# Attention and expert stages in one block, the last batch without work for a next one, its end between the first shared tiles

## The edit

Attention and experts are emitted into one block. Buffers of the expert stage lie over those of attention, each with a wait for its last reader. The loop covers 7 batches; the last is written out: no context and latents for a next batch, no k, v, q in its last two pairs, no scores beyond the end. In those pairs the shared expert's weights (loaded before) are split. The tail is cut into pieces that stand between steps of the first two shared tiles. GpSimd makes the low parts of the first two shared tiles (one before) and then scatters; ranking stands beside the second tile (the first before), the tile table beside the third.

```diff
-def attend(nc, sh, x, ...):
+def attention(nc, sh, es, mem, x, ...):
+    OWN = [(0, "k", 0), (1, "k", 1), (2, "v", 0), (4, "v", 1), (6, "q", 0)]
+    PLAN = [sorted(OWN + EXTRA.get(p, [])) for p in range(PAIRS)]
+    PLAN_LAST = [sorted((OWN if p < PAIRS - 2 else []) + [u for u in EXTRA.get(p, []) if u[1] in "yt"]) for p in range(PAIRS)]
...
-            with eng.Fori(0, B) as b:
+        with eng.Fori(0, LAST) as b:
                 for p in range(PAIRS):
                     slot(b, p)
+        for p in range(PAIRS):
+            slot(LAST, p)
...
+                if last(b) and p == PAIRS - 2 and j >= 4:
+                    split_weights(act, j // 2 - 2)
+                if last(b) and p == PAIRS - 1:
+                    split_weights(act, 2 + j // 2)
...
     def gpsimd(pool, tail):
-            for f in range(FT + 2):
-                pool.wait_ge(s_hhi, f + 1)
-                pool.tensor_tensor(hid_split[f % 4][:, 1], hid[f % 2][:], hid_split[f % 4][:, 0].bitcast(F32),
+        for s in range(2 * FT + 2):
+            pool.wait_ge(s_hhi, s + 1)
+            pool.tensor_tensor(hid_split[s % 4][:, 1], hid[s % 2][:], hid_split[s % 4][:, 0].bitcast(F32),
                                    ALU.subtract).then_inc(s_hlo, 1)
+            if s == 2:
+                constants()
+            if s == 6:
+                tail["last_rstd"]()
+
+        tail["zeroed"]()
+        for name in ("scores", "den", "o", "proj", "out", "xn", "lg"):
+            pool.wait_ge(*done[name])
             for b in range(STAGES):
                 pool.dma_start(stage[b][:, :, 0:D], xn_d[b].rearrange("(p t) d -> p t d", p=P)).then_inc(s_stage[b], 16)
             pool.wait_ge(s_idx, 1)
...
     def tensor(pe, tail):
+        tail["sums"]()
+        pe.wait_ge(*done["exp"])
             pe.wait_ge(s_wlo, FT // 2)
             pe.wait_ge(s_part[0], 16)
...
                     up_product(t, f)
                     down_product(t, f - 2)
-                    if t.batch == 0 and f == 6:
+                if t.batch == 0 and f == 3:
+                    tail["out"]()
+                if t.batch == 0 and f == 7:
+                    tail["rows"]()
+                if t.batch == 1 and f == 2:
+                    tail["route"]()
+                if t.batch == 1 and f == 6:
                         rank_rows()
...
     def scalar(act, tail):
                     hidden(s, f)
+                if t.batch == 0 and f == 6:
+                    tail["norm"]()
+                if t.batch == 0 and f == 7:
+                    tail["rows"]()
+                if t.batch == 1 and f == 2:
+                    tail["logits"]()
+                if t.batch == 1 and f == 3:
+                    act.wait_ge(s_maxed, 1)
+                    act.activation(probs, probs, ACT.Exp).then_inc(s_re, 1)
...
     def vector(v, tail):
+        tail["sums"]()
+        tail["out"]()
+        tail["rows"]()
+        shared_sum(shared(0))
...
+        shared_sum(shared(1))
...
             def body(t, n, m):
+            if isinstance(t.T, int) and t.T in (0, 1):
+                return
+            if t.batch == 2:
+                v.wait_ge(s_hlo, 2 * FT + 2)
+            for f in range(2, t.steps + (2 if n is not None else 0)):
                     hidden(t.c0 + f, f)
+                if t.batch == 2 and f - 2 < 5:
+                    tables(f - 2)
```

More of the change, by code:

```diff
@@ new lines, in attention, with last, plan, plan_before @@
+    BATCH_USES = sum(len(u) for u in PLAN)
+    BATCH_ACT = BATCH_USES - len(Y_SLOT)
+    assert BATCH_USES % 2 == 0
+    def last(b):
+        return isinstance(b, int) and b == LAST
+    def plan(b, p):
+        return PLAN_LAST[p] if last(b) else PLAN[p]
+    def plan_before(b, p):
+        return PLAN[PAIRS - 1] if p == 0 else plan(b, p - 1)
+    def before(b, p, count, whole):
+        if isinstance(b, int) and b >= LAST:
+            return LAST * whole + FIRST + sum(count(u) for u in PLAN_LAST[:p if b == LAST else PAIRS])
+        return b * whole + (FIRST + sum(count(u) for u in PLAN[:p]))
@@ new lines, in uses_before, with by_act, act_before, nth @@
+    def uses_before(b, p):
+        return before(b, p, len, BATCH_USES)
+    def by_act(uses):
+        return sum(kind != "y" for _, kind, _ in uses)
+    def act_before(b, p, i=0):
+        extra = by_act(plan(b, p)[:i]) if p < PAIRS and i else 0
+        return before(b, p, by_act, BATCH_ACT) + extra
+    def nth(b, p, kind, n):
+        return [u[1:] for u in plan(b, p)].index((kind, n))
+    def bank(b, p, i):
+        if isinstance(b, int):
+            return (uses_before(b, p) + i) % 2
+        return (FIRST + sum(len(u) for u in PLAN[:p]) + i) % 2
@@ new lines, in y_before, with stage_no, result_norm @@
+    def y_before(b, p):
+        return b * len(Y_SLOT) + sum(q < p for q in Y_SLOT)
+    def stage_no(b, kind, n):
+        return [u[1:] for u in (STAGED_LAST if last(b) else STAGED)].index((kind, n))
+    def result_norm(b):
+        return LAST * NORMS + 1 if last(b) else b * NORMS + NORMS
+    HS = S // 2
+    k_two, k_rope = sb("k_two", [P, 2, S]), sb("k_rope", [P, S])
+    kT, kT_swap = k_two[:, 0], k_two[:, 1]
+    ctx_raw, x_raw = sb("ctx_raw", [P, QT, D]), sb("x_raw", [P, QT, D])
+    v0 = sb("v_nat0", [P, KT, 2 * P])
@@ new lines, in attention @@
+    probs = sb("probs", [P, PROBS, 2, N])
+    k_all = sb("k_split", [P, 2, 2, S], F32R)
+    k_split = [k_all[:, i] for i in range(2)]
+    o = sb("o", [P, PAIRS, N])
+    q_all, qT = sb("q_split", [P, 4, N], F32R), sb("qT", [P, N])
+    q_split = [q_all[:, 2 * i:2 * i + 2] for i in range(2)]
+    sums = sb("sums", [P, 6, N])
+    p_sum, u_sb = [sums[:, 2 * i:2 * i + 2] for i in range(2)], [sums[:, 4 + i] for i in range(2)]
+    x_all = sb("x_all", [P, 3, QT, D])
+    x_in, x_out, xn = (x_all[:, i] for i in range(3))
@@ new lines, in attention, with batches @@
+    s_zeroed = sem("s_zeroed")
+    s_nstat, s_nvar, s_nrstd = sem("s_nstat"), sem("s_nvar"), sem("s_nrstd")
+    s_nshift, s_normed = sem("s_nshift"), sem("s_normed")
+    s_craw, s_xraw = sem("s_craw"), sem("s_xraw")
+    s_lo = sem("s_stagelo")
+    s_stage = [sem(f"s_stage{i}") for i in range(2)]
+    s_start = sem("s_start")
+    s_lg, s_lgout = sem("s_lg"), sem("s_lgout")
+    s_rw = sem("s_rw")
+    s_out = sem("s_out")
+    s_xnout = sem("s_xnout")
+    s_zero = sem("s_zero")
+    def batches(eng, slot):
+        with eng.Fori(0, LAST) as b:
+            for p in range(PAIRS):
+                slot(b, p)
+        for p in range(PAIRS):
+            slot(LAST, p)
@@ new lines, in slot, with finish @@
+                else:
+                    sp.wait_ge(s_proj, uses_before(b, p) + nth(b, p, "q", 0) + 1)
+                    shared_weights()
+            if last(b) and p == PAIRS - 2:
+                sp.wait_ge(s_rope, B * PAIRS)
+                first_rows()
+            stores(p, (4, 5))
+        batches(sp, slot)
+        def finish():
+            store_norm(LAST, B + 1, LAST * NORMS + 2)
+            for k in range(KD):
+                store_stage(B, "t", k, 2 + k)
+        return finish
@@ new lines, in gpsimd, with rstd, slot, last_rstd @@
+    def gpsimd(pool):
+        flat = xs.rearrange("r d -> (r d)").rearrange("(c p z) -> c p z", p=P, z=ZERO)
+        PARTS = flat.shape[0] // B
+        assert PARTS * B == flat.shape[0] and PARTS <= PAIRS
+        pool.memset(neg_half[:], -0.5)
+        for i in range(2):
+            pool.memset(p_sum[i], 1.0)
+            pool.memset(u_sb[i], 0.0)
+        pool.memset(rden[:], 1.0)
+        pool.memset(o[:], 0.0)
+        pool.memset(x_out, 0.0).then_inc(s_zeroed, 1)
+        pool.wait_ge(s_zeroed, 1)
+        def rstd(i, n):
+            pool.wait_ge(s_nvar, n)
+            pool.tensor_tensor(n_rstd[i][:], n_var[i][:], neg_half[:], ALU.pow).then_inc(s_nrstd, 1)
+        def slot(b, p):
+            if p < PARTS:
+                pool.dma_start(flat[b * PARTS + p], keep["zero"][:]).then_inc(s_zero, 16)
+            if last(b):
+                if p == NORMS - 1:
+                    rstd(NORMS - 1, result_norm(b))
+            elif p < NORMS:
+                rstd(p, b * NORMS + (p + 1))
+        batches(pool, slot)
+        def last_rstd():
+            rstd(NORMS - 1, LAST * NORMS + 2)
+        def zeroed():
+            pool.wait_ge(s_zero, 16 * flat.shape[0])
+        return dict(last_rstd=last_rstd, zeroed=zeroed)
@@ L720, in _, with last_out @@
             last.then_inc(s_den, 1)
+        def last_out():
             for i in range(2):
@@ L1042, in _, with last_sums @@
+                if last(b) and p == PAIRS - 2 and t >= 2:
+                    split_weights(v, t - 2)
+                if last(b) and p == PAIRS - 1:
+                    split_weights(v, 2 + t)
+        batches(v, slot)
+        def last_sums():
             v.wait_ge(s_rden, 32 * PAIRS * B + 32)
             v.wait_ge(s_u, B * PAIRS)
-            v.tensor_tensor(o[:, PAIRS - 2], u_sb[(PAIRS - 2) % 2][:], rden[:], ALU.mult).then_inc(s_o, 1)
```

(269 more changed lines are left out.)

2107 lines of the change are left out of this document (934 added, 1173 removed).

## What the kernel has to compute

```python
# x: (8, 512, 256); ctx: (8, 1024, 256); 16 heads of 64; 8 routed experts of width 1024, top 2, and one shared
def layer(x, ctx):
    q = layer_norm(layer_norm(x), g_lat, b_lat) @ Wq
    k, v = split(layer_norm(ctx, g_ctx, b_ctx) @ Wkv)
    k = rope(k, cos, sin)
    a = softmax(clip(q k^T / 8, -11, 11)) @ v
    x = x + a @ Wo + bo
    h = layer_norm(x)
    y = gelu(h @ shared_up) @ shared_down
    gates, experts = top_k(softmax(h @ router_w), 2)
    y = y + sum(gate * gelu(h @ up[e]) @ down[e])
    return x + y
```

## The kernel as it stood

| what | value |
|---|---|
| time, median of 3 runs | 2372.17 us (2370.98 to 2372.72) |
| the profiled execution's own time | 2369.83 us |
| its span | 2367.7 us |
| TensorE busy | 2268.8 us (96%) |
| VectorE busy | 1812.8 us (77%) |
| ScalarE busy | 1396.7 us (59%) |
| GpSimd busy | 313.1 us (13%) |
| TensorE busy, 60 to 1280 us (attention) | 1219.30 of 1220.00 us |
| TensorE busy, 1640 to 1660 us, clock granted | 10.56 of 20 us, 0.73 |
| TensorE busy, 1660 to 1680 us, clock granted | 9.43 of 20 us, 0.50 |
| TensorE busy, 1710 to 1720 us, clock granted | 3.23 of 10 us, 0.53 |
| output projections, TensorE, 544 matmuls (16 each) | 125.8 us |
| running sums of the probabilities, VectorE, 384 | 469.5 us, 1223 ns each |
| clip of two steps, VectorE, 257 | 317.7 us, 1236 ns each |
| sums of the second and third shared tile begin | 1740.50 and 1763.74 us |

### Its profile

How to read it: one execution, slowest core, us unless ns; L and a number is a source line. 1 busy time by engine, 2 the same in 40 slices (tenths; PEclk the granted TensorE clock), 3 DMA queues, 4 the chain that set the end, 5 groups by cost and what they waited for, 6 DMA issues and landing times. The chain is left out here.

```text
span 2367.7 us, 41435 instructions
## 1 busy us (share of the span) xinstructions
PE 2268.8 (96%) x13892; PEld 1574.5 (66%) x13892; DVE 1812.8 (77%) x2481; ACT 1396.7 (59%) x2082; POOL 313.1 (13%) x305
## 2 busy tenths in 40 slices
PE   3999999999999999999999999998699999999997
PEld 3655655655656565556565556555588888889996
DVE  4898789789889888978988988886524555557776
ACT  4666567567557656756756765663334555557772
POOL 2010010001001000000100100000473111212110
PEclk9999999999999999999999999999799999999999
DMA  6235325424423522532443352352574343436656
GB/s 238 80 107 167 85 81 161 119 69 130 142 90 107 174 79 79 175 103 82 131 130 94 101 177 77 90 171 73 186 254 150 122 133 110 142 116 213 222 192 218
DMA packets 149452, 317.78 MB, mean 134 GB/s; under 512 B 35136, under 2 KB 66496, under 8 KB 146048
## 3 DMA queue, kind: packets, MB, share of 16 engines
q1 hardware_dynamic: 138208, 281.64, 38.5%
q0 software_dynamic: 11040, 33.60, 3.8%
HBM read 197.17 MB, written 82.35 MB: 118 GB/s over the span
## 5 line engine op out<-in xcount | busy, mean ns | idle before, releaser
L739 ACT ACTIVATE probs<-scores 128x1024 f32<-128x1024 f32 x514 | 499.2, 1024 | 459.9 <-PE scores L584 414.9
L687 PE MATMUL pv_ps<-probs,v_nat 128*64 128x512 f32 x2048 | 496.0, 605 | 0.1
L976 DVE TENSOR_TENSOR p_sum<-p_sum,probs 128x1024 f32<-128x1024 f32 x384 | 469.5, 1223 | 6.7
L872 DVE TENSOR_SCALAR probs<-probs 128x2048 f32<-128x2048 f32 x257 | 317.7, 1236 | 168.5 <-ACT probs L739 168.3
L584 PE MATMUL scores<-q_split,k_split 64*128 64x512 f32 x3084 | 425.5, 408 | 0.7 <-ACT probs L739 0.4
L584 PEld LDWEIGHTS scores<-q_split,k_split 64*128 64x128 f32 x3084 | 270.3, 185 | 227.6 <-issue 181.7
L1444 PE MATMUL yp<-down,hid_split 128*128 128x256 f32 x2640 | 354.0, 284 | 16.5 <-DVE acc L1745 14.9
L1424 PE MATMUL hp<-xT,up 128*128 128x512 f32 (+1 forms) x1680 | 349.3, 350 | 19.3 <-DVE xT L1683 10.0
L1444 PEld LDWEIGHTS yp<-down,hid_split 128*128 128x128 f32 x2640 | 340.7, 190 | 35.4 <-issue 20.3
L1563 DVE TENSOR_TENSOR hid_split<-hid,hid_split 128x512 fp32r<-128x512 f32 x210 | 145.3, 692 | 239.7 <-ACT hid_split L1504 239.7
L1503 ACT ACTIVATE hid<-hp 128x512 f32<-128x512 f32 x220 | 131.3, 597 | 279.6 <-PE hp L1424 279.6
(11 more groups left out here) (199 smaller groups left out, 2251.5 us busy)
## 6 DMA issues: line engine op xcount, KB each, us to landing
kT_swap<-kT SPq DMA_DIRECT2D x264, 128.0 KB, 2.3
w<-wpack SPq DMA_DIRECT2D x66, 512.0 KB, 4.0
raw<-L_ffn_routed_up SPq DMA_DIRECT2D x27, 1024.0 KB, 5.8
raw<-L_ffn_routed_down SPq DMA_DIRECT2D x27, 1024.0 KB, 5.5
rden<-rden_rows SPq DMA_DIRECT2D x128, 128.0 KB, 2.9
ctx_parts<-stage SPq DMA_DIRECT2D x32, 512.0 KB, 3.2
ctxs<-ctx_parts SPq DMA_DIRECT2D x16, 1024.0 KB, 7.0
sorted_rows<-zero POOLq DMA_DIRECT2D x64, 162.5 KB, 2.7
```

Of the source, the lines that this page charges most:

```text
L687: last = pe.matmul(pv_ps[64 * head:64 * head + 64], v_nat[p // 2 % 2][:, j, cols:cols + 64], probs[:, j % PROBS, head], start=j == 0, stop ...
L739: act.activation(probs[:, j % PROBS], scores[j % 2][:], ACT.Exp, scale=float(HD) ** -0.5).then_inc(s_exp, 1)
L872: v.tensor_scalar(pr, pr, EXP_LO, EXP_HI, ALU.max, ALU.min).then_inc(s_clip, 2)
L976: v.tensor_tensor(to, to, probs[:, j % PROBS], ALU.add).then_inc(s_add, 1)
```

## Timing with the edit

Run time went down by 1.0%.

The kernel takes 2347.18 us (median; 2346.91 to 2348.07) against 2371.57 us for the kernel before in the same comparison: a ratio of 0.9899 (95% interval 0.9882 to 0.9916), 24.4 us less. The span of the profiled execution falls from 2367.7 to 2345.3 us.

The account below looks back on a forecast made before the run. TensorE was taken as the limit in attention, with waits on other engines' chains between attention and experts. The terms -13 - 32 + 23 + 2 = -20 us gave 2352 us, expected between 2338 and 2365.

Parts of the forecast that it names:

- The cut last batch: Attention's last batch: 9 us less for two pairs' projections, 4 us less for transposes and scores, together 13 us.
- From attention's last matmul to the second tile's sum: Way from attention into the first two shared tiles: 101.8 us shrinks to about 70, a gain of 32 us.
- two tiles of 23.2 us each: The first two shared tiles' own time, counted within the about 70 us after attention's matmuls.
- The scatter wait: Sixth tile, step 3: TensorE waits about 23 us for sorted rows, as GpSimd's scatters start 6 us after the sum.
- The lower clock after the wait: After TensorE's wait for sorted rows: it runs at a lower clock for a moment, costing 2 us.
- The other side: Tail pieces between steps stall engines: first two tiles 95 us, last pairs gain nothing; about 2390 us; slower had chance 0.07.

## Review

### Why the prediction was right

The main cause of the measured 24.4 us (22.4 by the spans of the two traces) is that the last batch and the way from attention to the second shared tile became 50.7 us shorter (16.5 and 34.2 us), and that the scatters of rows on GpSimd gave 24.4 us of it back as a wait of TensorE that the kernel before didn't have (that this number is the same as the gain is chance). With half of the scatters left out the wait vanished and the kernel took 2321.22 instead of 2347.18 us.

- **The cut last batch**, said to bring 13 us: it brought 16.5. The first five pairs, which lose transposes, gave 2.6 us (4 were said, with the scores), the rest of the batch 13.9 (9 were said). The direction was right, the size was off: the prediction let VectorE take over as the limit and hold each of the last two pairs at about 20 us, but from one pair's matmul of sums to the next and to the end they measured 20.0 and 17.4 us, down from 26.05 and 22.4, and the stretch ahead of them, into which their first projections reach, 19.2 instead of 22.2. With the removed projection matmuls put back on TensorE alone, the kernel took 2359.63 us, 12.5 us more. So it was TensorE's work, and not the other engines', that had set the length. It sets most of it still: TensorE is busy for 35.2 of the 37.4 us of these two stretches and VectorE for 34.7, and VectorE holds TensorE up for 2.2 us only.
- **From attention's last matmul to the second tile's sum**, said to shrink from 101.8 to about 70 us: it was 67.6. With the whole tail moved back ahead of the first tile, in the same single block and with the weights still split early, it was 83.0 us and the kernel took 2362.96 us. So the placing between the steps is worth 15.4 us of this stretch. Of the other 18.8, 8.5 lie ahead of the first tile (weights split early, no border between blocks; how these two share it wasn't tried) and 10.3 within the two tiles. The kernel before had there a wait of 9.4 us, in which VectorE made the table of tiles, after the ranking, ahead of the first tile's sum; the change moved both behind that sum. The prediction didn't name this gain; it is contained in its two tiles of 23.2 us each.
- **The scatter wait**, said to be 23 us: it was 24.4. The prediction gave as the reason that GpSimd makes the low parts of the second tile too. It does, comes free at 1690.27 us, fetches for 4.5 us and scatters from 1695.27; the transposes follow at 1789.57, 100.4 us after the second tile's sum, where about 99 was said. TensorE wanted the rows 76.0 us after it (75 said). When the six fetches were issued between the low parts, the scatters started 4.9 us earlier and the wait fell to 18.7 us; that run's 2343.82 us fits, but its interval overlaps that of the changed kernel, so the trace carries this point. The reason was only a part of it, though, and that the number came out all the same is in part luck. The scatters also need VectorE's rank numbers, which the change moved from 33.3 us ahead of the second tile's sum to 2.9 us ahead (1686.28 us). With the early fetches GpSimd already waited 0.22 us for them. Scatters that started with the rank numbers would start 9.0 us earlier, so an estimate of 15 us of the 24.4 would be left without any delay by GpSimd: most of the wait comes from the late ranking and the length of the scatters.
- **The lower clock after the wait**, said to cost 2 us: the way from the first transposes of sorted rows to the second took 28.6 us with the wait and 26.0 without, 2.6 us. The granted clock is 0.50, the lower of the two levels (1.2 of 2.4 GHz), while TensorE stands idle from 1770 us to the transposes at 1789.57, and 0.74 in the 10 us from 1790. The Trainium skill, "TensorE: Matmul & The Clock Gate", Part 1 on the clock gate, says that the idle array's clock is gated to half and activity releases it; this trace agrees, with 0.50 in the wait.
- **The other side**, that the pieces between the steps would stall the engines in turn: between the end of attention and the second tile's sum TensorE waits 1.8 us (norm), 2.0 (ranking) and 1.1 (GpSimd's low parts), 5.0 us together; with the tail ahead of the first tile it was 15.5.

The sum came out at -20 us against -22.4 by the spans and -24.4 by the medians. Not foreseen: some 2 us more after the first routed tile. Of these, 1.3 us lie in the small routed tiles: 13 of them take 154.10 us before and 155.38 after (transposes at 2131.99 to 2286.09 and 2107.10 to 2262.48). The cause was not tried and stays open.

### What to carry to other kernels

When a stage is pulled forward, follow each engine that has a long serial piece of work behind it, not only the one that is the limit, and everything that this piece needs to start: here GpSimd's 88.6 us of scatters needed VectorE's rank numbers and GpSimd itself free. Both had been there some 30 us ahead of the second tile's sum, and came within 3 us of it when the ranking was moved beside that tile and GpSimd took over its low parts. The gain on the way there counts in full only as far as that moment moves with it; count the distance from the serial piece's start to the place that wants its result, before and after. A cheap repair is to issue what such an engine needs before its long piece in the gaps of the short tasks; here, with GpSimd's fetches of rows so placed, the wait fell by 5.7 of its 24.4 us, until the rank numbers came last.

### What the runs showed of the hardware that was not expected

An indirect transfer's row on GpSimd lasts 0.97 us at the least, and the next follows some 0.30 us later, mostly without a wait that the profile shows. The 14 transfers from 1766.13 us on, in which the other engines have almost no work, last 0.97 us in the mean, the 50 before them, most of them beside a busy TensorE, 1.04. If all had lasted 0.97 us, the 88.6 us would be 3.5 shorter, an estimate. So the length of the scatters is mainly GpSimd's time per transfer, and less load elsewhere would take off little of it. The Trainium skill, "Perfetto Trace Analysis", on the DMA instruction of GpSimd, says that the profiler ends such a row when the descriptors are generated and not when the data have moved; this trace agrees in so far as the load of the sorted rows is issued at 1786.2 us, 2.3 us after the last scatter's row ends at 1783.88.
